# One decoder layer on eight cores: full-height setup products, earlier first and second codes, and a new order ahead of the first prefix

### Which function is being tuned?

```python
h = E[token_ids] @ P.T                      # E 32000x128, P 512x128
x = layernorm(h)
q, k, v, a, g = split(x @ w_in.T, 5)        # w_in 2560x512, 16 heads of 32
q = q * rsqrt(mean(q*q per head) + eps)
a = clip(sigmoid(a + 2), 0.6, 0.9995)
u = tanh(k) * v
# per chunk of 64 tokens, the state carried over the chunks
prefix = cumprod(a); states = prefix * (state + cumsum(u / max(prefix, 1e-6)))
y = sigmoid(g) * (q * states) + (1 - sigmoid(g)) * v
h = h + y @ w_out.T
x = layernorm(h)
# Wg, Wu 4096x512, Wd 512x4096: two 4-bit codes per byte, one scale per 32 values
h = h + (gelu(x @ Wg.T) * (x @ Wu.T)) @ Wd.T
```

### Which lines change?

Five things change together. The two one-row products ahead of the fold (the transposed iota, and the last row of the table spread over the partitions) become products of 128 rows: the row of the table is loaded into a zeroed 128-row tile that GpSimd clears first, the identity compares the product with 128 times the iota, and the filling products on zeros around them are 2 and 4 of 512 columns and 2 of 128 columns, where there were 4 and 1. The first codes are loaded ahead of the fourth piece of w_in and no longer wait for the gathers; the second codes go behind the sixth piece. VectorE's `join_signs(0)` stands right behind `magnitudes(0)`; `shift_low(1)`, `magnitudes(1)`, `scales_high`, `scales_low` and `undo_factors` stand ahead of the first prefix. ScalarE runs `convert(0, 0)`, `convert(0, 1)` and `scale_scales` earlier. TensorE makes the Gram matrix before the first fold, and its later folds, `turn_q` and `open_sum(0)` change places with the pieces.

```diff
--- before.py
+++ after.py
@@ -58,7 +58,7 @@
 PT_BANK, GRAM_BANK, Q_BANK, MEAN_BANK, EMB_BANK = 0, 1, 0, 3, 4
 WARM_BANK, IOTA_BANK, LAST_BANK = 5, 6, 7
 X2_BANK, GATE_BANK = 2, 4
-WARM_FIRST, WARM_SECOND = 4, 1
+WARM_FIRST, WARM_SECOND, WARM_SHORT = 2, 4, 2
 Q_HEADS = D // HEAD_DIM
 
 
@@ -150,7 +150,7 @@
         ones = sb("ones", [P, P], F32)
         mean = sb("mean", [P, P], F32)
         p_sum = sb("p_sum", [P, P], F32)
-        last_row = sb("last_row", [1, P], F32)
+        last_row = sb("last_row", [P, P], F32)
         q_sum = sb("q_sum", [P, TT, Q_HEADS], F32)
         bias = sb("bias", [P, 4], F32)
         warm = sb("warm", [P, 4], F32)
@@ -171,8 +171,8 @@
         rstd = sb("rstd", [P, 2, TT], F32)
         ps = ctx.enter_context(nc.psum_tensor("ps", [P, 8, W], F32))
 
-        ids_in, last_in, p_in, scales_in, w_out_in = (
-            sem("ids_in"), sem("last_in"), sem("p_in"), sem("scales_in"), sem("w_out_in"))
+        last_zero, ids_in, last_in, p_in, scales_in, w_out_in = (
+            sem("last_zero"), sem("ids_in"), sem("last_in"), sem("p_in"), sem("scales_in"), sem("w_out_in"))
         emb_in = [sem(f"emb_in{t}") for t in range(TT)]
         w_in_in = [sem(f"w_in_in{j}") for j in range(N_PIECES)]
         packed_in = [sem(f"packed_in{s}") for s in range(PACKED_SLOTS)]
@@ -237,15 +237,15 @@
             load_w_in(0)
             load_w_in(1)
             load_w_in(2)
+            load_packed(0)
             load_w_in(3)
             sp.wait_ge(gathers_issued, 1)
-            load_packed(0)
             load_w_in(4)
             sp.dma_start(flat(scales_sb), all_scales).then_inc(scales_in, 16)
             load_w_in(5)
+            load_packed(1)
             load_w_in(6)
             load_w_in(7)
-            load_packed(1)
             load_w_in(8)
             load_w_in(9)
             sp.dma_start(flat(w_out_sb), w_out).then_inc(w_out_in, 16)
@@ -266,6 +266,7 @@
                 nc.gpsimd.dma_start(scl[:, g % 2].rearrange("p s m w -> p (s m w)"), src)\
                     .then_inc(scl_in[g % 2], 16)
 
+            nc.gpsimd.memset(last_row[:, :], 0.0).then_inc(last_zero, 1)
             nc.gpsimd.memset(gmax[:, :], 0.0).then_inc(pool_zero, 1)
             pool.wait_ge(rows_ready, 1)
             pool.wait_ge(last_copied, 1)
@@ -406,41 +407,42 @@
                 nc.scalar.activation(sg[:, 0, :], piece(0, G), ACT.Sigmoid).then_inc(g_sig, 1)
 
             act.dma_start(ids_sb[:, :], ids).then_inc(ids_in, 16)
-            act.dma_start(last_row[:, :], table[VOCAB - 1:VOCAB, :]).then_inc(last_in, 16)
+            act.wait_ge(last_zero, 1)
+            act.dma_start(last_row[0:1, :], table[VOCAB - 1:VOCAB, :]).then_inc(last_in, 16)
             act.wait_ge(ones_ready, 1)
             nc.scalar.activation(warm[:, 0:1], bias[:, 0:1], ACT.Sqrt)
             copy_last_row()
-            copy_wc(0)
             copy_gram()
             copy_pt()
+            copy_wc(0)
             copy_wc(1)
             copy_emb(0)
             copy_emb(1)
+            copy_wc(2)
             root_first(0)
             root_first(1)
-            copy_wc(2)
+            convert(0, 0)
             copy_embs(0)
             copy_embs(1)
             copy_wc(3)
             square_q(0)
             square_q(1)
-            convert(0, 0)
+            convert(0, 1)
             root_q(0)
+            copy_wc(4)
+            scale_scales()
             root_q(1)
-            copy_wc(4)
             nc.scalar.activation(warm[:, 1:2], bias[:, 0:1], ACT.Sigmoid)
             decay(0)
             copy_wc(5)
             key(0)
             value(0)
-            scale_scales()
             copy_wc(6)
+            copy_wc(7)
             decay(1)
-            copy_wc(7)
             value(1)
             key(1)
             copy_wc(8)
-            convert(0, 1)
             first_gate()
             copy_wc(9)
             last_gate(0)
@@ -473,9 +475,13 @@
                 for _ in range(n):
                     nc.tensor.matmul(ps[:, WARM_BANK, :], zeros[:, 0:P], zeros[:, :], start=True, stop=True)
 
+            def keep_warm_shortly(n):
+                for _ in range(n):
+                    nc.tensor.matmul(ps[:, WARM_BANK, 0:P], zeros[:, 0:P], zeros[:, 0:P], start=True, stop=True)
+
             def spread_last_row():
                 pe.wait_ge(last_in, 16)
-                nc.tensor.matmul(ps[:, LAST_BANK, 0:P], ones[0:1, :], last_row[:, :], start=True, stop=True)\
+                nc.tensor.matmul(ps[:, LAST_BANK, 0:P], ones[:, :], last_row[:, :], start=True, stop=True)\
                     .then_inc(last_spread, 1)
 
             def make_mean():
@@ -647,14 +653,15 @@
             pe.wait_ge(zeros_ready, 1)
             keep_warm(WARM_FIRST)
             pe.wait_ge(ones_ready, 1)
-            nc.tensor.matmul(ps[:, IOTA_BANK, 0:P], iota[0:1, :], ones[0:1, :], start=True, stop=True)\
+            nc.tensor.matmul(ps[:, IOTA_BANK, 0:P], iota[:, :], ones[:, :], start=True, stop=True)\
                 .then_inc(iota_turned, 1)
             keep_warm(WARM_SECOND)
             spread_last_row()
+            keep_warm_shortly(WARM_SHORT)
             make_mean()
             turn_p()
+            make_gram()
             fold(0)
-            make_gram()
             fold(1)
             fold(2)
             turn_emb(0)
@@ -664,26 +671,26 @@
             fold(3)
             turn_embs(0)
             turn_embs(1)
+            fold(4)
             make_q(0)
             make_q(1)
-            fold(4)
             make_piece(2)
+            fold(5)
             make_piece(3)
-            fold(5)
+            turn_q(0)
             make_piece(4)
             fold(6)
+            turn_q(1)
+            fold(7)
             make_piece(5)
-            turn_q(0)
-            fold(7)
             make_piece(6)
-            turn_q(1)
             make_piece(7)
             fold(8)
+            open_sum(0)
+            make_piece(8)
             fold(9)
-            make_piece(8)
             make_last_piece(0)
             make_last_piece(1)
-            open_sum(0)
             project(0, 0)
             project(1, 0)
             open_sum(1)
@@ -939,7 +946,8 @@
 
             def make_identity():
                 dve.wait_ge(iota_turned, 1)
-                V_.tensor_tensor(ident[:, :], iota[:, :], ps[:, IOTA_BANK, 0:P], ALU.is_equal)\
+                V_.scalar_tensor_tensor(ident[:, :], iota[:, :], float(P), ps[:, IOTA_BANK, 0:P], ALU.mult,
+                                        ALU.is_equal)\
                     .then_inc(ident_ready, 1)
 
             def sum_p():
@@ -971,6 +979,7 @@
             V_.memset(flat(starts[:, :, :]), 0.0)
             shift_low(0)
             magnitudes(0)
+            join_signs(0)
             first_variance(0)
             clamp_variance(0)
             first_variance(1)
@@ -979,22 +988,23 @@
             invert_std(1)
             scale_emb(0)
             scale_emb(1)
-            join_signs(0)
             largest_scales()
             sum_q(0)
+            shift_low(1)
+            scale_factors()
             sum_q(1)
             invert_q(0)
+            magnitudes(1)
+            norm_q(0)
             invert_q(1)
-            scale_factors()
-            norm_q(0)
+            scales_high()
             norm_q(1)
+            scales_low()
+            undo_factors()
             prefix(0)
             key_value(0)
             weigh_key_value(0)
             scan_memory(0)
-            scales_high()
-            scales_low()
-            undo_factors()
             prefix(1)
             query_memory(0)
             key_value(1)
@@ -1016,15 +1026,13 @@
             add_value(1, second_tile)
             scale_high(0, 1)
             x2_low(0)
-            shift_low(1)
-            scale_low(0, 1)
             second_stats(1)
             second_variance(1)
-            magnitudes(1)
+            scale_low(0, 1)
             second_norm(1)
             join_signs(1)
+            x2_low(1)
             scale_high(0, 2)
-            x2_low(1)
             scale_low(0, 2)
             dve.wait_ge(undo_ready, 1)
             for s in range(STEPS):
```

### What does the profiler show before the change?

One profiled execution on the slowest core, in us unless ns is written; L12 is line 12 of the kernel. 1 busy time (PEld: TensorE's weight loads), 2 busy tenths in 40 slices (PEclk: granted clock), 3 DMA queues, 4 the chain that ended last, 5 costly groups with the idle time before them and its releaser, 6 DMA issues.

```text
span 180.8 us, 3168 instructions; the slowest of 8 cores (179.3 to 180.8 us)
## 1 busy us (share of the span) xinstructions
PE 173.2 (96%) x1339; PEld 138.1 (76%) x1339; DVE 135.1 (75%) x186; ACT 86.4 (48%) x105; POOL 7.7 (4%) x18
## 2 busy tenths in 40 slices
PE   7999999978979999999999999999999999999994
PEld 2687588863469987887878778787877878788762
DVE  3605979999999999999999979598597952702113
ACT  3023697378137837729719515745552573111200
POOL 0410000200000101001001001000100000000000
PEclk9999999999999999999999999999999999999999
DMA  7899999395002613804605402600700000000003
GB/s 126 269 290 287 311 341 319 85 198 108 0 4 87 145 33 91 174 0 126 138 13 153 99 0 53 125 0 2 160 17 0 0 4 0 0 4 0 0 0 116
DMA packets 4831, 17.53 MB, mean 97 GB/s; under 512 B 690, under 2 KB 977, under 8 KB 4690
## 3 DMA queue, kind: packets, MB, share of 16 engines
q1 hardware_dynamic: 3456, 11.01, 20.1%
q0 software_dynamic: 1216, 6.32, 16.8%
q10 hardware_dynamic: 146, 0.00, 0.0%
HBM read 10.62 MB, written 0.52 MB: 62 GB/s over the span
## 4 chain that ended last, share of the span: by engine, by line
PE 76%; DVE 13%; ACT 3%; DMA 3%; issue 2%; SPq 0%; DVEq 0%
PE ps L605 45%; PE ps L638 23%; PE ps L523 5%; DMA early<-w_in 3%; DVE region L865 1%; DVE w L751 1%; DVE w L756 1%; DVE parts_sb L780 1%; PE ps L531 1%; ACT w L304 1%; DVE late L912 1%; DVE region L860 1%; DVE region L871 1%; DVE stats L900 1%; DVE region L855 1%
## 5 line engine op out<-in xcount | busy, mean ns | idle before, releaser
L605 PE MATMUL ps<-x2T,w 128*128 128x256 f16 (+1 forms) x480 | 43.3, 251 | 0.0
L605 PE MATMUL ps<-x2T,early 128*128 128x256 f16 x384 | 43.2, 273 | 0.0
L605 PEld LDWEIGHTS ps<-x2T,w 128*128 128x128 f16 x480 | 39.0, 98 | 3.8 <-issue 0.6
L605 PEld LDWEIGHTS ps<-x2T,early 128*128 128x128 f16 x384 | 37.6, 98 | 4.3
L924 DVE SCALAR_TENSOR_TENSOR region<-region,undo,ps 128x512 f32<-128x512 f32 x16 | 11.9, 746 | 23.3 <-PE ps L605 23.1
L383 ACT ACTIVATE region<-region 128x512 f16<-128x512 f32 x16 | 10.1, 631 | 35.0 <-DVE region L924 35.0
L304 ACT ACTIVATE w<-codes 128x2048 f16<-128x2048 fp8e4 x12 | 22.7, 1898 | 0.4 <-DVE codes L736 0.4
L304 ACT ACTIVATE early<-codes 128x2048 f16<-128x2048 fp8e4 x12 | 22.7, 1895 | 0.0
L638 PE MATMUL ps<-w,region 128*128 128x256 f16 (+1 forms) x144 | 22.1, 308 | 0.0
L638 PE MATMUL ps<-early,region 128*128 128x256 f16 (+1 forms) x144 | 21.8, 308 | 0.0
L376 ACT ACTIVATE region<-ps,undo 128x512 f32<-128x512 f32 x16 | 10.9, 682 | 21.5 <-PE ps L605 21.5
(11 more groups left out here) (118 smaller groups left out, 124.9 us busy)
## 6 DMA issues: line engine op xcount, KB each, us to landing
scl<-parts_sb POOLq DMA_DIRECT2D x8, 768.0 KB, 5.7
early<-w_in SPq DMA_DIRECT2D x10, 512.0 KB, 9.5
packed_sb<-packed SPq DMA_DIRECT2D x8, 384.0 KB, 3.8
w_out_sb<-w_out SPq DMA_DIRECT2D x1, 1024.0 KB, 16.8
late<-all_scales SPq DMA_DIRECT2D x1, 768.0 KB, 8.9
early<-p_rows SPq DMA_DIRECT2D x1, 256.0 KB, 3.3
out<-late SPq DMA_DIRECT2D x1, 256.0 KB, 2.1
out<-late SPq DMA_DIRECT2D x2, 128.0 KB, 1.9
```

The costliest lines, as they stand in the source:

```text
L605: last = nc.tensor.matmul(ps[:, GATE_BANK + 2 * b + m, i * TOK + first:i * TOK + first + count], w[:, ws, m, 1 - kt // 2, at:at + P], x2T[ ...
```

### How fast was the old version?

| what | value |
|---|---|
| median of 3 runs | 182.64 us |
| profiled execution, its own time | 182.57 us |
| span of its slowest core; of the 8 cores | 180.8 us; 179.3 to 180.8 us |
| busy: TensorE, VectorE, ScalarE, GpSimd | 173.2, 135.1, 86.4, 7.7 us |
| VectorE busy in 18 to 26, 26 to 34, 34 to 43, 43 to 55 us | 7.02 of 8, 7.57 of 8, 8.49 of 9, 11.76 of 12 us |
| VectorE's longest wait for the first codes (line 721) | 6.0 us, to 13.67 us |
| all_scales: issued, then to landing | 10.06 us, 8.9 us |
| table load of the sigmoid (line 431) | 24.36 us, 1.28 us |
| first prefix (line 830) starts | 26.46 us |
| DMA engines' busy share in 6 to 12, 12 to 18, 18 to 26 us | 0.96, 1.00, 1.02 |

### What did the forecast say?

VectorE was taken to set the pace up to the second token tile's transposes, with TensorE running without a wait afterwards. Terms -1.2 - 0.6 + 0.3 + 0.5 gave about -1.0, taken as -0.8: 181.8 us, range 180.9 to 183.0.

### Faster or slower?

Run time went up by 12.7%.

| | before | changed |
|---|---|---|
| median | 182.49 us (182.32 to 182.88, 4 runs) | 205.72 us (205.53 to 206.26, 4 runs) |
| ratio, 95% interval | | 1.1274, 1.1243 to 1.1306 |
| span of the cores | 179.3 to 180.8 us | 203.4 to 203.7 us |
| mean granted clock of a core, profiled execution | 0.999 to 1.000 | 0.850 on all eight |

The kernel became 12.7% slower.

A forecast was written before the change was run, and what follows sets the result against it.

The forecast's parts named there:

- The first fold at the higher clock, behind 128-row products: TensorE's first fold, 3.75 us before, should run at the higher clock; embeddings and statistics come up to 2 us sooner.
- The scales, landing near 19.0 us and bounding the start of VectorE's stretch: Ahead of largest_scales: the scales' transfer lands near 19.0 us, so VectorE's dense stretch starts 1.2 us sooner, not 3.
- The sum, about -1.0 us: Whole kernel: -1.2 - 0.6 + 0.3 + 0.5 us, about -1.0, of which -0.8 was taken.
- the new waiting: Terms against the gain: 0.3 us holding shift_low(1) for the second codes, and some 0.5 us at root_q(1).
- 0.3 us for the second codes: VectorE ahead of the first prefix: second codes land near 21.7 us and hold shift_low(1) some 0.3 us.
- 0.5 us for root_q(1): ScalarE: convert(0, 1), 1.9 us, and scale_scales stand ahead of root_q(1), some 0.5 us of new waiting.
- the earlier scales: Start of VectorE's dense stretch: scales landing near 19.0 us let it begin 1.2 us sooner.
- the moved join_signs: VectorE: join_signs(0), 1.75 us between first statistics and largest_scales, goes into the idle 6 us awaiting the first codes.
- the 0.43 us before key_value(0): VectorE's supposed idle time there, to be filled; with the 0.8 us wait for root_q, a gain of about 0.6 us.
- The strongest way to the other side: Before prefix(0): two converts and scale_scales delay ScalarE's sigmoid, VectorE idles 2 us, time 183.3 us; slower overall given 0.16.

### Why was the prediction wrong?

Forecast were 181.8 us (180.9 to 183.0) and a small gain; it took 205.72 us against 182.49.

**The main cause** is TensorE's granted clock. In the changed kernel it fell to 0.81 on all eight cores at 11 to 12 us and stayed there until 173.6 to 174.3 us. A round of the MLP (48 and 18 products) took 9.45 us instead of 7.84; from the second tile's transposes to the end that adds 19.4 of the 23 us, and the later start of those transposes the other 3.6. Most of that start is the clock's too: they began at 57.3 to 57.8 us on the eight cores, and with the old head, at full clock, at 53.6 to 55.0 on seven of eight.

What brought it is the head: with the old one-row products and filler put back into the changed kernel it took 184.9 us (10 executions, no core below a mean of 0.990); with the new head alone put into the kernel before it took 206.5 us (4 executions, all with dropped cores). The one-row products alone, with the new filler kept, gave 185.2 us and no drop.

What the traces show between the head and the drop is this. With the 128-row products TensorE is at 2.4 GHz before 6 us on the slowest core, and the eight Gram products take 1.16 us where they take 2.02 with the old head; the folds then run at the full level from the first on, on all cores at once; and at 11 to 12 us the granted clock falls to 0.81. That the early level is the link is argued and not shown: no run had the early level without the 128-row products, in the run with the new head alone two cores with the early level never fell, and a kernel with the old head and the late level fell on another chip near 12.5 us. That the load of real products is part of it rests on one kernel in two executions: with the first three folds on zeros, at the same early level, no core fell to 0.81, and it took 184.8 us. Not settled is why the cores drop at 11 us and not sooner, and how much load it takes. The kernel before dropped too, in 2 of 19 executions on one chip and in 5 of 7 on another, where its own median was 206.39 us. So the 12.7% is the loss on a chip on which the kernel before keeps its clock; the changed kernel as it stands was measured on one chip only.

The Trainium skill describes such a limiter in "TensorE: Matmul & The Clock Gate", section "Seeing it yourself": a peak-current limit that takes a whole die to 13/16 of the clock once three of its cores run dense products, holds while the load lasts, and isn't tripped by zeroed operands. The traces agree on the ratio (0.81), and the two executions with zeros in the first three folds, none of which fell to 0.81, fit it. They differ in that pairs dropped and not whole dies (cores 0 and 1 at 0.85 beside 2 and 3 at 0.99 and 1.00 in one execution), that the clock came back near 174 us under the same load, and that the kernel before ran 124 us of dense products on eight cores at 1.00.

**The first fold at the higher clock, behind 128-row products.** This came true: three folds in 5.71 us, where they had taken 7.37. The step that failed is the one that was never written down: the forecast took the profile's granted clock of 1.00 as fixed, and counted a faster stretch as free. Neither the range nor the sentence on the other side (183.3 us) held any fall of it.

**The scales, landing near 19.0 us and bounding the start of VectorE's stretch.** Right in kind, and in number the forecast was about 1 us late: largest_scales, the reduction that needs them, started at 18.03 us after 0.39 us of waiting for that transfer; before the change at 18.5 to 20.2 on the eight cores.

**The sum, about -1.0 us.** Wrong in sign even without the drop. With the old head, so at full clock but for a short dip, the reordered kernel took 1.0087 times the time before (1.0045 to 1.0129); with open_sum(0) put back as well, its cores at full clock took 181.0 us in the mean against 179.9 before. The mis-sized term is the new waiting, put at 0.3 us for the second codes and 0.5 us for root_q(1). For the second codes VectorE didn't wait at all. But on a core at full clock of that last kernel it waited 2.0 us ahead of sum_q(0) and 0.9 us ahead of the two inversions, 2.9 us against 0.8 before. Two steps drawn forward now stand between the scaled embeddings and q: ScalarE's convert(0, 0), 1.89 us, ahead of the copies of the scaled embeddings, which began at 18.81 us there, and TensorE's fold(4), from 17.90 us, ahead of make_q, which began at 19.64 as that fold ended. The forecast named only convert(0, 1) and scale_scales. The wait of 2.0 us for q eats what the earlier scales and the moved join_signs gave. The first prefix started at 30.02 us on that core (24.83 to 26.46 on the cores before), with the scale splitting and part of the second codes' unpacking already done. One entry on the gain side was misread too: the 0.43 us before key_value(0), counted as idle time, had the scan before it at work, which ran 1.23 us from 27.27, and key_value(0) started at 28.41.

**The strongest way to the other side: ScalarE late with the sigmoid, VectorE idle 2 us before the first prefix, 183.3 us.** A wait of that size came, but ahead of sum_q(0) and for q; before the first prefix VectorE didn't wait on that core. Neither case had a fall of the clock, so this way misses the 205.72 us as widely.

**A wait that wasn't in the sum.** open_sum(0) moved ahead of the eighth piece and held TensorE 2.1 us for VectorE. Some cores then ran at 0.50 for about 3 us: 183.0 us on such a core, 180.2 to 181.4 on the others of the same execution. With open_sum(0) put back, none of the 18 cores that kept the full clock showed it.

### What carries over to other kernels?

Bringing TensorE to its higher level sooner isn't always free on eight cores: look at the granted clock of every core after each change to the head of a kernel, on more than one chip, before reading anything else of a slower trace. When work is drawn forward into an engine's idle time, follow the engine that feeds it too: a 1.9 us conversion on ScalarE and a 1.9 us fold on TensorE, put ahead of q, made VectorE wait 2.0 us for it. And a wait of 2 us on TensorE can cost as much again through its level: with open_sum(0) drawn forward and the old head, cores whose mean clock shows the short stay at 0.50 (0.990 or 0.991) took 182.9 us in the mean, the others 180.8.

### What did the runs show of the hardware?

- A granted clock of 0.81 that began at 11 to 12 us and ended at 173.6 to 174.3 us on all eight cores; in the run with the new head alone it began near 11.5 us on core 0 and had ended by 172.
- It comes by pairs of cores: with the new head alone, 0 to 3 and 6 to 7 had a mean near 0.85, 4 and 5 1.00 in the same execution, spans 203.3 to 204.4 and 178.9 to 181.8 us. Cores 6 and 7 fell only at 22 to 23 us and rose again at 181 to 182, so the low stretch is about as long wherever it starts: 159 us there, 162 to 163 in the changed kernel.
- Once it was longer or deeper: in one execution of the kernel before one pair had a mean of 0.824 and took 211.5 and 212.8 us.
- At 0.81 the products' rounds took 1.21 times as long (9.45 against 7.84 us), 1/0.81 being 1.23.
- Chips differ: the unchanged kernel had at least one dropped pair in 0 of 4, 2 of 19 and 5 of 7 executions on three chips.
- One-row and 128-row products took the same time (the iota's 0.79 us in both forms), but TensorE's level behind them differed: in the kernels that have them ahead of the first fold, the Gram products took 1.80 to 2.08 us behind the one-row form and 1.16 to 1.57 us behind the other.
